# Two directions' decays joined into one product per head and tile; gating on GpSimd; an expert stage's first weights on one queue

## The diff under test

- Instead of scaling rows by dt (`xdt`), log dt is added to the exponent (`steps.minus`), so that L carries dt. Both directions then multiply the same rows `xl`: DVE adds the two masked L of a tile, and one set of eight products takes the place of two. The clamp at 1 becomes a clamp at 3e38.
- The product with the gate `zs` moves from DVE to GpSimd.
- The gating matmuls and their activations are spread between the turns of B and of the rows, and both queues' orders are adapted; DVE finishes a tile before it masks the next but one.
- In the expert stage all w2 loads go on SyncE's queue between those of w1, b2 comes in one load, and the first stores of rows wait for later tiles.

```diff
# route_and_steps
+                act.wait_ge(floored, 1)
+                nc.scalar.activation(lw[:], w[:], ACT.Ln).then_inc(logged, 1)
...
+                v.tensor_scalar(w[:], steps.dt[:], LEAST_NORMAL, None, ALU.max).then_inc(floored, 1)
...
-                v.tensor_copy(steps.minus[:].rearrange("p d t h -> p (d t h)"), psM[:].rearrange("p d n -> p (d n)")).then_inc(minus_ready, 1)
+                dve.wait_ge(logged, 2)
+                v.tensor_tensor(steps.minus[:].rearrange("p d t h -> p (d t h)"), psM[:].rearrange("p d n -> p (d n)"),
+                                lw[:].rearrange("p d t h -> p (d t h)"), ALU.add).then_inc(minus_ready, 1)
# mamba, tensor: turn
+                    gates(0)
+                    gates(1)
+                    pe.wait_ge(xc_ready, i * CT + 4)
+                    turn_b(0)
+                    gates(2)
+                    turn_b(1)
                     pe.wait_ge(xc_ready, (i + 1) * CT)
-                    pe.wait_ge(fd_ready, i)
                     turn_rows(0)
                     turn_rows(1)
+                    gates(CPB - 1)
+                    pe.wait_ge(fd_ready, i)
                     skips(0)
...
-                        pe.wait_ge(L_ready, i * U + u + 1)
-                        pe.wait_ge(xdt_ready, i * U + u + 1)
+                        pe.wait_ge(L_ready, i * CPB + t + 1)
                         for h in range(NH):
-                            mm = nc.tensor.matmul(psY[t % 2][:, h * HD:(h + 1) * HD], L[:, u % NL, h], xdt[:, u % 2, h * HD:(h + 1) * HD],
-                                                  start=False, stop=(d == 1), skip_group_check=True)
+                            mm = nc.tensor.matmul(psY[t % 2][:, h * HD:(h + 1) * HD], L[:, 2 * t % NL, h], xl[:, t, h * HD:(h + 1) * HD],
+                                                  start=False, stop=(h == NH - 1), skip_group_check=True)
...
+                    diagonal(1)
+                    products(2)
+                    turn_tile(0)
+                    diagonal(2)
+                    output(0)
+                    products(3)
+                    turn_tile(1)
+                    diagonal(3)
+                    output(1)
                     turn_tile(CPB - 2)
# mamba, scalar
+                    gates(0)
+                    gates(1)
+                    take_b(0)
+                    silu(i, CT - 2)
+                    silu(i, CT - 1)
+                    gates(2)
+                    take_b(1)
+                    take_rows(0)
+                    take_rows(1)
+                    gates(CPB - 1)
...
# mamba, gpsimd
-                        nc.gpsimd.tensor_tensor(by_head(xdt[:, u % 2]), by_head(xl[:, t]), heads(dtb[:, d, t]), ALU.mult).then_inc(xdt_ready, 1)
+                    def gate(t):
+                        pool.wait_ge(summed, i * CPB + t + 1)
+                        nc.gpsimd.tensor_tensor(y[:, t % 2], y[:, t % 2], zs[:, t], ALU.mult).then_inc(gated, 1)
+                    skip_rows(0)
+                    skip_rows(1)
+                    gate(0)
+                    skip_rows(2)
+                    rms(0)
+                    gate(1)
...
# mamba, vector
+                        for d in range(2):
+                            u = 2 * t + d
+                            dve.wait_ge(decayed, i * U + u + 1)
+                            v.scalar_tensor_tensor(out=L[:, u % NL], in0=L[:, u % NL], scalar=LARGE,
+                                                   in1=masked[:, t % 2, d].unsqueeze(1).to_broadcast([P, NH, P]),
+                                                   op0=ALU.min, op1=ALU.mult).then_inc(L_masked, 1)
+                        dve.wait_ge(L_masked, i * U + 2 * t + 2)
+                        v.tensor_tensor(L[:, 2 * t % NL], L[:, 2 * t % NL], L[:, (2 * t + 1) % NL], ALU.add).then_inc(L_ready, 1)
...
-                        v.tensor_tensor(y[:, b], y[:, b], zs[:, t], ALU.mult).then_inc(gated, 1)
...
-                    for u in range(1, U + 1):
-                        if 1 < u < U:
-                            decays(u)
-                        count = off(u - 1, count)
-                        if u >= 2 and u % 2 == 0:
-                            finish(u // 2 - 1)
-                        if u >= 6 and u % 2 == 0:
-                            outputs((u - 6) // 2)
+                    for t in range(CPB):
+                        count = off(2 * t, count)
+                        count = off(2 * t + 1, count)
+                        finish(t)
+                        if t + 2 < CPB:
+                            decays(t + 2)
+                        else:
+                            outputs(t - 2)
# one_expert_each, sync
+                load_w1(0)
+                load_w2(0)
+                load_w1(1)
+                sp.dma_start(b2[:], b2_bc).then_inc(b2_in, 16)
+                load_w1(2)
+                load_w2(1)
+                load_w1(3)
+                load_w2(2)
+                load_w2(3)
+                load_w1(4)
...
# one_expert_each, gpsimd
-                    pool.wait_ge(y_ready, j + 1)
+                    pool.wait_ge(y_ready, max(j, min(LAG + j // 2, N - 1)) + 1)
...
-                    pool.wait_ge(w2_loaded[e], 2 * 16)
-                    if e + 1 < NE:
-                        load(e + 1)
+                    pool.wait_ge(w2_loaded[e], 16)
```

More of the change, by code:

```diff
@@ L45 @@
 CLAMP = 10000.0
+LARGE = 3.0e38
 DECAY = 0.01 * 0.01
@@ L626, in route_and_steps @@
         minus_ready = s.sem("minus_ready")
+        floored = s.sem("floored")
         a_ready = s.sem("a_ready")
@@ L743, in _ @@
                 dve.wait_ge(summed, 4)
-                v.tensor_copy(steps.minus[:].rearrange("p d t h -> p (d t h)"), psM[:].rearrange("p d n -> p (d n)")).then_inc(minus_ready, 1)
+                dve.wait_ge(logged, 2)
+                v.tensor_tensor(steps.minus[:].rearrange("p d t h -> p (d t h)"), psM[:].rearrange("p d n -> p (d n)"),
+                                lw[:].rearrange("p d t h -> p (d t h)"), ALU.add).then_inc(minus_ready, 1)
                 dve.wait_ge(minus_ready, 1)
 def mamba(nc, C, xT_d, x_d, w, steps, a_rows_d, out_d, choice, places):
-    Z_AT = 0
-    BT_AT = Z_AT + CPB
+    BT_AT = 0
     XT_AT = BT_AT + 2
@@ L787, in mamba @@
         minus = s.sb("minus", [P, 2, CPB, NH])
-        dtb = s.sb("dtb", [P, 2, CPB, NH])
         fac = s.sb("fac", [P, 2, 2, CPB, NH])
@@ L797, in mamba @@
         masked = s.sb("masked", [P, 2, 2, P])
-        xdt = s.sb("xdt", [P, 2, DI])
         xfd = s.sb("xfd", [P, 2, DI])
@@ L828, in mamba @@
         bank_ready = s.sem("bank_ready")
+        gate_made = s.sem("gate_made")
         conv_made = s.sem("conv_made")
@@ L847, in mamba @@
         L_ready = s.sem("L_ready")
-        xdt_ready = s.sem("xdt_ready")
+        L_masked = s.sem("L_masked")
         diag_used = s.sem("diag_used")
@@ L908, in _ @@
                     if i:
-                        sp.wait_ge(bank_ready, (i - 1) * USES + BT_AT)
+                        sp.wait_ge(gate_made, i * CPB)
                         sp.dma_start(xT[:], xT_d[:, i * SEQ:(i + 1) * SEQ].rearrange("(k p) t -> p k t", p=P)).then_inc(xT_in, 16)
@@ L951, in turn, with gates @@
                 def turn(i, ahead):
-                    for t in range(CPB):
+                    def gates(t):
                         if t < 2:
@@ L961, in turn, with turn_b @@
                                                   start=(k == 0), stop=(k == KD - 1))
-                        mm.then_inc(bank_ready, 1)
-                    pe.wait_ge(xc_ready, i * CT + 4)
-                    for d in range(2):
+                        mm.then_inc(gate_made, 1)
+                    def turn_b(d):
                         use = BT_AT + d
@@ L1018, in products, with diagonal @@
                         mm.then_inc(g_ready, 1)
[L1020 to L1027, removed]
-                            pe.wait_ge(near_ready, i + 1)
-                            for m in range(DI // P):
-                                nc.tensor.matmul(psY[t % 2][:, m * P:(m + 1) * P], near[:, m, t * P:(t + 1) * P], d_diag[:, m],
-                                                 start=(m == 0), stop=False, skip_group_check=True)
-                        pe.wait_ge(L_ready, i * U + u + 1)
-                        pe.wait_ge(xdt_ready, i * U + u + 1)
+                    def diagonal(t):
+                        if t >= 2:
+                            pe.wait_ge(y_read, i * CPB + t - 1)
+                        elif t == 1:
+                            pe.wait_ge(fd_ready, i + 1)
+                        if t == 0:
+                            pe.wait_ge(near_ready, i + 1)
+                            pe.wait_ge(tok_ready, (i + 1) * (2 + CPB))
+                        for m in range(DI // P):
+                            nc.tensor.matmul(psY[t % 2][:, m * P:(m + 1) * P], near[:, m, t * P:(t + 1) * P], d_diag[:, m],
+                                             start=(m == 0), stop=False, skip_group_check=True)
```

(100 more changed lines are left out.)

## The program it belongs to

```python
dt = softplus(dt + dt_bias)                       # per token, direction and head
x2 = concat([x, flip(x)]); BC = concat([BC_fw, flip(BC_bw)])
# ssd(xh * dt, A * dt, B, C, chunk 128):
Y_diag = einsum('bcln,bcsn,bhcls,bcshp->bclhp', C, B, exp(segsum(A * dt)), xh * dt)
Y_off  = einsum('bcln,bchpn,bhcl->bclhp', C, states, exp(A_cs))
y  = y_fw + y_bw + x_og * repeat(fd, 64)
yg = y * silu(z)
yn = yg * rsqrt(mean(yg * yg) + EPS) * norm_w
out = yn @ out_proj_w.T
# first mixture of experts: one expert of eight for each token
h1 = relu(xt @ W1[e] + b1[e]);  y = (h1 @ W2[e] + b2[e]) * gate
```

## The kernel as it stood

| what | value |
|---|---|
| median of 3 runs | 1991.44 us (1990.48 to 2004.54) |
| the profiled execution's own time, and its span | 1999.52 us, 1997.8 us |
| mean granted TensorE clock | 0.953 |
| busy: PE, DVE, ACT, POOL | 1788.6, 1367.1, 1187.8, 442.3 us |

### One profiled run, no edit

How to read it: one execution, slowest core, us unless ns; L and a number is a source line. 1 busy time by engine, 2 the same in 40 slices (tenths; PEclk the granted TensorE clock), 3 DMA queues, 4 the chain that set the end, 5 groups by cost and what they waited for, 6 DMA issues and landing times. The chain is left out here.

```text
span 1997.8 us, 33833 instructions
## 1 busy us (share of the span) xinstructions
PE 1788.6 (90%) x10009; PEld 1240.7 (62%) x10090; DVE 1367.1 (68%) x3026; ACT 1187.8 (59%) x2870; POOL 442.3 (22%) x422
## 2 busy tenths in 40 slices
PE   6689999999999899999768978999989898989897
PEld 2456766675675689999624364655556464656555
DVE  3867777877877412222165978888888797888885
ACT  5255566566466212222153438888888888888886
POOL 2032442452253425221120110020202011020101
PEclk9789999999999899999978979999999999999999
DMA  5511221231221287554193772252425332443311
GB/s 171 194 53 63 95 84 60 87 109 65 78 95 64 89 316 254 180 180 168 42 323 124 189 205 62 78 109 69 109 69 108 68 86 66 85 97 85 90 27 32
DMA packets 143790, 226.12 MB, mean 113 GB/s; under 512 B 17725, under 2 KB 110015, under 8 KB 143648
## 3 DMA queue, kind: packets, MB, share of 16 engines
q1 hardware_dynamic: 124464, 179.95, 29.6%
q0 software_dynamic: 19184, 44.45, 8.5%
HBM read 174.26 MB, written 50.99 MB: 113 GB/s over the span
## 5 line engine op out<-in xcount | busy, mean ns | idle before, releaser
L2354 DVE TENSOR_SCALAR att_scores<-att_psS 128x512 f32<-128x512 f32 x512 | 352.1, 688 | 92.5 <-PE att_psS L2184 57.4
L2303 ACT ACTIVATE att_prob<-att_scores,att_shift 128x512 f32<-128x512 f32 x512 | 383.1, 748 | 24.6 <-DVE att_shift L2370 24.5
L2312 ACT COPY att_pT<-att_psT 128x512 f32<-128x512 f32 x512 | 305.9, 598 | 131.0 <-PE att_psT L2192 130.3
L2362 DVE CUSTOM_DVE_ANT_0 att_scores<-att_scores,first_decay 128x512 f32<-128x512 f32 x512 | 351.0, 686 | 0.0
L2192 PEld LDWEIGHTS att_psT<-ident,att_prob 128*128 128x128 f32 x2048 | 244.3, 141 | 158.4 <-issue 97.7
L2192 PE MATMUL att_psT<-ident,att_prob 128*128 128x128 f32 x2048 | 314.4, 277 | 19.4 <-ACT att_pT L2312 16.0
L2184 PE MATMUL att_psS<-first_ks,first_qs 128*128 128x512 bf16 x431 | 165.0, 384 | 15.6 <-DVE att_scores L2354 13.3
L2206 PE MATMUL att_psO<-att_pT,att_v 128*32 128x512 f32 x1024 | 138.2, 613 | 42.2 <-ACT att_pT L2312 37.8
L1580 ACT ACTIVATE ffn_hT<-ffn_psH,ffn_b 128x128 f32<-128x128 f32 x156 | 44.6, 368 | 194.4 <-PE ffn_psH L1536 194.4
L1160 ACT ACTIVATE mamba_L<-mamba_am,mamba_minus 128x128 f32<-128x128 f32 x512 | 153.1, 388 | 0.1
L1536 PEld LDWEIGHTS ffn_psH<-ffn_xT,ffn_w 128*128 128x128 f32 x1248 | 145.3, 192 | 3.4 <-issue 1.5
(11 more groups left out here) (316 smaller groups left out, 2891.6 us busy)
## 6 DMA issues: line engine op xcount, KB each, us to landing
ffn_w<-in_w SPq DMA_DIRECT2D x39, 1024.0 KB, 4.9
mamba_am<-a_rows SPq DMA_DIRECT2D x64, 512.0 KB, 3.8
first_qs<-q_parts SPq DMA_DIRECT2D x256, 64.0 KB, 3.0
first_ks<-k_parts SPq DMA_DIRECT2D x256, 64.0 KB, 3.0
xn<-xn_all SPq DMA_DIRECT2D x16, 512.0 KB, 6.1
ffn_w<-in_w POOLq DMA_DIRECT2D x8, 1024.0 KB, 6.6
att_w<-in_inter POOLq DMA_DIRECT2D x7, 1024.0 KB, 5.3
att_w<-in_outer POOLq DMA_DIRECT2D x7, 1024.0 KB, 7.4
```

The costliest lines, as they stand in the source:

```text
L2303: nc.scalar.activation(prob[:, n % NP], scores[:, n % NCL], ACT.Exp, bias=shift[:, h % 2, t:t + 1], accum_out=total[:, octet % 2, t, j, i: ...
L2312: nc.scalar.copy(pT[:, h % HEADS_T, :, t * P:(t + 1) * P], bank_of("turn", n)[:].rearrange("p (k q) -> p k q", k=CPB)).then_inc(pT_ready, 1)
L2354: vec.tensor_scalar(scores[:, n % NCL], psS[n % NS][:], -CLAMP, CLAMP, ALU.max, ALU.min).then_inc(clipped, 1)
L2362: vec.tensor_tensor_reduce(scores[:, n % NCL], scores[:, n % NCL], decay[:, FAR - t * P:FAR - t * P + SEQ], 1.0, -2.0 * CLAMP, ALU.mult, A ...
```

## Timing with the edit

Slower: a run takes 3.0% more time than it did.

| what | before | after |
|---|---|---|
| median | 1995.43 us (1990.45 to 2011.21, 10 runs) | 2050.71 us (2043.72 to 2073.30, 10 runs) |
| ratio after to before | | 1.0295, 95% interval 1.0246 to 1.0345 (of the two medians: 1.028) |
| profiled execution's own time, span | 1999.52, 1997.8 us | 2068.79, 2067.1 us |
| mean granted TensorE clock | 0.953 | 0.916 |
| busy PE, DVE, POOL | 1788.6, 1367.1, 442.3 us | 1808.1, 1368.3, 376.5 us |

The ten times of the kernel after lie in two groups, six from 2043.72 to 2050.96 us and four, at lower mean clocks, from 2068.28 to 2073.30 us, and the profiled execution belongs to the second, so that the two profiles show 69.3 us of loss where the medians show 55.3.

The account below looks back on a forecast made before the run. PE was taken to bound the passes before the change; after it, DVE's 59 us plus 8 to 9 of waits give 67 to 68 a pass. Eight passes save about 37 us, expert loads 4: 1950 us, range 1922 to 1978.

Parts of the forecast that it names:

- Joining halves the products: Diagonal part of each mamba pass: 128 PE products (17.2 us) are halved, 8.6 us less; PE falls from about 69 to 60.
- DVE sets the pace in the diagonal part: In each tile of the diagonal part, DVE has some 8 us of work against 7.5 on PE, so PE waits.
- DVE rises from 57 to 59 us: In each pass, DVE loses four gating products (2.8 us) and gains four sums (4.6 us together).
- 1.15 forecast: One of DVE's four new sums of 128x1024 in a pass takes about 1.15 us, by near's 2293 ns for 2048 elements.
- Eight passes save 37 us: All eight mamba passes together save about 8 x 4.6 = 37 us.
- 67 to 68: A mamba pass after the change takes 67 to 68 us: DVE's 59 us and 8 to 9 us of waits.
- 8 to 9: DVE's waits in a pass, such as at its start for turned rows, xdd and first state products: 8 to 9 us.
- The reordered loads win 4 us in the expert stage: At the expert stage's start, where PE is busy 46.3 of 50 us, reordered loads win an estimated 4 us.
- The strongest way to the other side: In a pass, GpSimd's gate, later finish and PE's waits line up, clock below 0.97: 74 us a pass, kernel about 2008 us.
- Slower by over 1%: Whole kernel: the changed one is slower by over 1%; chance 0.05, against 0.80 for faster by over 1%.

## Review

### Why the prediction was wrong

The forecast was 1950 us (1922 to 1978), faster; the kernel took 2050.71 us against 1995.43, a ratio of 1.0295.

The main cause: joining the two directions put a sum on DVE in front of PE's only set of diagonal products, so that PE waits 2 to 3 us before three of the four sets of a pass. Behind each of these waits the granted clock is at 0.50, and PE's work there takes nearly twice as long. In two of the four tiles PE and DVE take turns (12.3 and 13.25 us for a tile), so the slower PE lengthens the pass, from 72.0 to 81.2 us. With the joining alone undone (two sets of products again, no sum, all else kept) the kernel took 1973.63 us and the clock in the passes was 1.00. With the joining kept and only ten useless products put before each wait for the sum it took 2005.29 us, also at a clock of 1.00. Holding the clock up, with nothing else mended, thus gave back 45 us by the medians; taking the joining out gave back 77. In a pass that is 8.4 and 12.1 us, so that even with the clock held by the useless products the joining cost 3.7 us instead of saving any.

- "Joining halves the products, 8.6 us less on the engine that bounds; PE falls from about 69 to 60 us in a pass." The number of products was halved, but PE's time for them fell by 4.1 us only, from 17.2 to 13.1 us in a pass, since one took 389 ns instead of 292, and with the rest of its work PE was busy 72.1 us. This is the step that failed first: it took PE's price of an instruction as fixed while making PE wait for a sum. At full clock the 64 products take 7.6 to 7.9 us (in the kernels with the useless products) and 128 take 14.9 (in the kernel without the joining), so the halving is worth about 7 us; the 292 ns held a slow stretch already.
- "DVE sets the pace in the diagonal part, some 8 us for a tile against 7.5 on PE, and PE waits." This step failed with it. It took the longer of the two as the pace, as if they ran side by side. They didn't: the products of B by C that DVE masks next stood on PE behind the diagonal set and, in one tile, the output, and DVE waited 12.0 us in a pass for them. The longest tile took 13.25 us, about DVE's 4.2 and PE's 9.0 in sum; at full clock, with the useless products and the same order, it took 10.2 (mask at 367.15 to mask at 377.35). With these products issued one step earlier and nothing else changed, it took 8.9 us (mask at 363.01 to mask at 371.93) and DVE did not wait in it, a pass took 71.5, and the kernel 1993.31 us. DVE then does set the pace, as forecast, but for that order and not for the order of the change.
- "DVE rises from 57 to 59 us." The sum was well priced (1.15 forecast, 1.22 measured), but DVE's busy time in a pass went from 54.9 to 55.1 us: the forecast's start was read from one window and was some 2 us too high, and the eight maskings of a pass, kept at 1517 ns, fell from 12.1 to 9.4 us. DVE's work was not the trouble; its waits were.
- "Eight passes save 37 us." They lost: 9.2 us for each of seven. Even with the early products and the useless ones together a pass took 70.6 us, not 67 to 68: DVE was busy 58.6 us, as forecast, but idle for 12.0 instead of 8 to 9. Half of these 12.0 us are waits for ScalarE in the convolutions, which the forecast did not name.
- "The reordered loads win 4 us in the expert stage." It takes 289.1 us instead of 290.3: about 1 us, of no weight.
- The strongest way to the other side was told as gate, finish and waits one behind another, with the clock below 0.97 because PE idles, and 74 us for a pass. The clock and PE's new waits were what happened, larger (0.84 over the passes, 81.2 us). Slower by over 1% got a chance of 0.05, which was too little: in the kernel before, the clock of one window of nine us in a pass was already 0.81, behind a wait of PE of 2.13 us. The gate was no part of it: no wait of PE or DVE names the gate, and the kernel with the joining undone has the same gate and is the fastest.

What is shown and what isn't: that holding the clock and mending the order each suffice to bring the pass from 81.2 to 72.8 and 71.5 us is measured by the two kernels that mend one each, and that they overlap by the one that mends both. That GpSimd and DVE's maskings hold each other up rests on coinciding rows of the timeline and on the shorter maskings after the xdt products had gone; no run changed GpSimd's work alone. Which of the change's other parts (logarithms and no xdt, gate, order of the gating matmuls, loads) gives the 25 us by which the kernel without the joining beats the one before was not tried one by one.

### What to carry to other kernels

Work taken from PE may be worth nothing when another engine must then deliver before PE can go on: ask what PE does in the new gap, and read the granted clock of short windows, not of the whole span. Where two engines hand tiles back and forth, put the small product that starts the other engine's next turn ahead of the long ones, or the times of the two add up instead of overlapping. Two sets of products, the first of which runs while the second is being prepared, can beat one joined set of half the work.

### What the runs showed of the hardware

- In one pass of the kernel after, the granted clock stood at 0.50 to 0.52 for 12.7, 6.8 and 5.5 us, with PE busy 12.25, 6.57 and 5.42 us of them. Each stretch began behind a wait of PE of 1.98 (and 0.86), 2.71 and 2.93 us; none was longer than 3 us. In the kernel that only issued the masked products earlier it fell once, behind waits of 1.98 and 0.96 us, for products from 357.1 us on, and was at full rate again by 364.1; waits of 1.03 and 2.09 us later in that pass were followed by no fall.
- Ten 128x128 products of no use for 2.40 us in each tile held the clock at 1.00 through all seven passes. In the kernel with the old order they ended within 0.3 us of the sum that PE waits for, or before it.
- Two maskings of 128x1024 on DVE take 2.36 us alone and 3.95 us where GpSimd multiplies at the same time; GpSimd's 128x512 product then takes 2.02 us instead of 1.04.
